# Layer norms and routing exponentials of a two-layer transformer kernel moved from GpSimd to ScalarE, with fillings moved to other steps

## The chip, the cores and the metric

The kernel runs on one core of a Trainium2 chip. The time is device microseconds of one execution. The engines are TensorE (PE in the profile; PEld is its weight load), VectorE (DVE), ScalarE (ACT), GpSimd (POOL) and SyncE (SP), whose queue issues nearly all transfers. Every engine runs its own instruction list in order, and the lists are tied together by semaphores.

## The reference, cut to what matters

Two layers on x of 8 x 128 tokens of width 128. Four sub-layers follow one another, and each adds its result to x: attention 0 (16 heads, 256 keys: 128 of a context and 128 of x), mixture 0 (16 experts, 4 chosen), attention 1 (16 heads, softmax over heads) and mixture 1 (a base MLP and 8 experts, 2 chosen). Ahead of each, and once more inside attention 0, tokens are normalised.

```python
m = mean(x); v = var(x); out = (x - m) / sqrt(v + eps)           # _layernorm, five times per token
scores = softmax(hidden @ router_weight.T + router_bias)          # routing, 16 experts (mixture 0)
topk_w, topk_i = top_k(scores, 4)
glu = gate * sigmoid(gate * 1.702); activated = (up + 1) * glu    # each expert
out = sum(sel * topk_w)
probs = softmax(logits); topw, topi = top_k(probs, 2)             # routing, 8 experts (mixture 1)
```

## The kernel before, in words

The tokens are held as two halves of 4 batches (512 columns each). Attention 0 is 32 steps n (8 head groups by 4 batches), mixture 0 is 32 units u (2 halves by 16 experts), attention 1 is 16 units (half a batch of queries each), and mixture 1 is 54 sub-steps n (2 halves by 9 MLPs by 3 chunks). Products in full precision are done as three passes of split operands (`x_hi`, `x_lo`, `exp_hi`, `exp_lo`); the low parts of the expert weights are made by GpSimd (L476, L533) from the high parts that ScalarE rounds.

The order is written by hand. Each engine has a loop over the same steps, and small pieces of work, the fillings, are hung on steps by the tables `AUX0`, `AUX_F0`, `AUX_A1` and `AUX_F1`: `("turn", i)` transposes a normalised half on TensorE, `("piece1", k)` is a projection piece of attention 1, `("logit", r)` the router product, `("wt", r)` the transposed routing weights. TensorE does a filling at its step, ScalarE and VectorE at the same step or one or two later.

Ten norms (`A0A`, `A0B`, `P0A`, `F0A`, `P0B`, `F0B`, `A1A`, `A1B`, `F1A`, `F1B`; A0, P0, F0, A1, F1 say what the norm feeds, A and B the half) each cover four batches. VectorE takes the statistics (`moments`, L845 to L857). For the first norm ScalarE takes the root and VectorE normalises. For the nine others `norm` on GpSimd does both: a power on 128x4 (L458), then four subtract-and-multiply instructions on 128x128 (L304), each batch then being transposed by TensorE (L1229). The routing exponentials 1 and 3 are a power of e on GpSimd (L472); 0 and 2 run on ScalarE (L625), where the table of activation functions holds Exp in the attention stages, and Gelu or Silu in the mixtures. VectorE waits for the exponential in `route_scores`.

In mixture 0, unit u: ScalarE makes gelu (L725) and the up part (L730), GpSimd clips (L510), VectorE multiplies by the routing row that a transfer has spread over partitions (L1060) and by the clipped part (L1066), and TensorE takes the down product. SP's queue holds, per unit, the weights of unit u + 5, the down weights of u + 2 (after the down product of u) and the routing row of u + 3.

At the start GpSimd clears `q_blk` and both value tensors with three instructions of 128x4096 (L437, L439), while VectorE works on the first norm.

## Time and profile before

| | us |
|---|---|
| median of 3 runs | 485.49 (482.74 to 488.3) |
| profiled execution | 487.12 |
| its span, first to last instruction | 485.3 |
| PE, DVE, POOL, ACT busy | 396.3, 325.5, 296.2, 238.5 |
| mean granted TensorE clock | 0.934 of full speed |

A start time is counted from the first instruction. "Busy" is time in which an engine executes; the granted clock is the share of full speed that TensorE was allowed. A stretch on the time axis and the program: 0 to 23 start, 23 to 131 attention 0, 131 to 260 mixture 0, 260 to 352 attention 1, 352 to 485 mixture 1.

### The profile page before, as it was taken

What the parts mean: (1) busy time and instruction counts of PE and PEld (TensorE: products, weight loads), DVE (VectorE), ACT (ScalarE), POOL (GpSimd) and SP (SyncE); (2) the same over time, 40 slices, a digit from 0 to 9 for tenths busy, and PEclk for the clock granted to TensorE, in tenths of its full rate; (3) what the DMA queues carried; (4) which work ended last, traced back from release to release, by engine and by line L of the source; (5) the groups of instructions that cost most, each with busy time, mean ns of one, the idle gap of its engine ahead of it and who ended that gap; (6) DMA issues with size and microseconds to landing.
All of it is one profiled execution on the core that took longest, in us unless ns stands there. A gap on an engine that the chain in (4) does not pass through costs nothing. (4 is left out here: it accounts for less than half of the span.)

```text
span 485.3 us, 7602 instructions
## 1 busy us (share of the span) xinstructions
PE 396.3 (82%) x2626; PEld 290.1 (60%) x2626; DVE 325.5 (67%) x588; ACT 238.5 (49%) x420; POOL 296.2 (61%) x265
## 2 busy tenths in 40 slices
PE   0799999898896878469993687868789589999995
PEld 0566778575683546346661466656568366777773
DVE  6677766645536543636663648886688399997995
ACT  3446665434554444335662233423366356776662
POOL 9056333545436588745941466978666838865873
PEclk9989999979999889779997779998899979999999
DMA  7300000000043335035457101300132225433322
GB/s 244 97 23 24 22 24 23 23 12 11 16 107 121 84 111 147 19 102 138 138 138 186 44 1 33 86 1 2 28 110 70 68 68 138 130 124 120 103 87 64
DMA packets 29640, 37.45 MB, mean 77 GB/s; under 512 B 3619, under 2 KB 18979, under 8 KB 29603
## 3 DMA queue, kind: packets, MB, share of 16 engines
q1 hardware_dynamic: 29602, 36.97, 26.7%
q8 instruction: 21, 0.34, 0.3%
q14 instruction: 17, 0.13, 0.1%
HBM read 32.11 MB, written 0.66 MB: 68 GB/s over the span
## 5 line engine op out<-in xcount | busy, mean ns | idle before, releaser
L1217 PE MATMUL ps<-x_hi,exp_hi 128*128 128x512 f32 (+1 forms) x172 | 85.0, 494 | 8.0 <-DVE vals L1164 6.9
L485 POOL TENSOR_TENSOR shift<-cst,neg_max 128x512 fp32r<-128x512 f32 x32 | 33.2, 1039 | 63.6 <-DVE neg_max L1005 63.4
L1217 PE MATMUL ps<-x_lo,exp_hi 128*128 128x512 f32 (+1 forms) x172 | 70.8, 412 | 0.0
L1217 PE MATMUL ps<-x_hi,exp_lo 128*128 128x512 f32 (+1 forms) x172 | 70.3, 409 | 0.0
L1170 DVE TENSOR_TENSOR q_blk<-vals,q_blk 128x512 fp32r<-128x512 f32 (+1 forms) x54 | 60.0, 1111 | 5.9 <-ACT q_blk L594 5.8
L677 ACT ACTIVATE room<-ps 128x512 f32<-128x512 f32 x64 | 35.0, 595 | 41.6 <-PE ps L1217 41.4
L1217 PE MATMUL ps<-spare,exp_d 128*128 128x512 f32 x64 | 37.4, 668 | 16.3 <-DVE spare L1066 16.2
L533 POOL TENSOR_TENSOR exp_lo<-exp_f,exp_hi 128x704 fp32r<-128x704 f32 x18 | 31.1, 1726 | 30.7 <-ACT exp_hi L594 30.7
L1217 PE MATMUL ps<-q_blk 128*128 128x512 f32 (+1 forms) x162 | 47.5, 403 | 1.6 <-POOL q_blk L538 1.2
L1217 PEld LDWEIGHTS ps<-x_hi,exp_hi 128*128 128x128 f32 (+1 forms) x172 | 33.2, 193 | 25.1 <-DVE vals L1164 8.6
L805 ACT ACTIVATE spare<-ps 128x512 f32<-128x512 f32 (+1 forms) x54 | 32.0, 593 | 30.4 <-PE ps L1217 28.7
L1005 DVE TENSOR_REDUCE neg_max<-ps 128x2 f32<-128x510 f32 x64 | 40.9, 679 | 8.9 <-PE ps L1217 8.5
L510 POOL TENSOR_SCALAR spare<-room 128x512 f32<-128x512 f32 x32 | 24.5, 765 | 35.8 <-ACT room L730 34.6
L1217 PE MATMUL ps<-q_blk,k_st 128*128 128x512 f32 (+1 forms) x128 | 39.0, 371 | 7.7 <-DMA q_blk<-q_st 7.5
L1217 PEld LDWEIGHTS ps<-x_lo,exp_hi 128*128 128x128 f32 (+1 forms) x172 | 33.3, 194 | 15.2 <-issue 8.0
L594 ACT ACTIVATE exp_hi<-exp_f 128x256 fp32r<-128x256 f32 (+1 forms) x50 | 27.5, 550 | 28.0 <-DMA exp_f<-experts_dram 28.0
L594 ACT ACTIVATE q_blk<-vals 128x512 fp32r<-128x512 f32 (+1 forms) x54 | 33.6, 623 | 13.0 <-DVE vals L1164 13.0
L1164 DVE TENSOR_TENSOR vals<-spare,ps 128x512 f32<-128x512 f32 (+1 forms) x54 | 36.5, 677 | 4.2 <-PE ps L1217 3.8
L1217 PEld LDWEIGHTS ps<-x_hi,exp_lo 128*128 128x128 f32 (+1 forms) x172 | 33.1, 192 | 9.2
L725 ACT ACTIVATE room<-ps,biases 128x512 f32<-128x512 f32 x32 | 21.9, 684 | 31.9 <-DVE spare L1066 25.4
L1060 DVE SCALAR_TENSOR_TENSOR room<-room 128x512 f32<-128x512 f32 x32 | 25.0, 780 | 18.4 <-DMA room<-route 18.4
L1217 PEld LDWEIGHTS ps<-q_blk 128*128 128x128 f32 (+1 forms) x162 | 29.9, 191 | 11.6 <-POOL q_blk L538 3.0
(154 smaller groups left out, 888.0 us busy)
## 6 DMA issues: line engine op xcount, KB each, us to landing
room<-route SPq DMA_DIRECT2D x48, 256.0 KB, 3.6
exp_f<-experts_dram SPq DMA_DIRECT2D x18, 352.0 KB, 4.4
exp_f<-experts_dram SPq DMA_DIRECT2D x32, 128.0 KB, 3.4
exp_d<-experts_dram SPq DMA_DIRECT2D x18, 192.0 KB, 3.9
q_blk<-q_st SPq DMA_DIRECT2D x48, 64.0 KB, 2.1
exp_d<-experts_dram SPq DMA_DIRECT2D x32, 64.0 KB, 1.9
room<-qk_w_dram SPq DMA_DIRECT2D x2, 512.0 KB, 6.3
q_blk<-q_st SPq DMA_DIRECT2D x4, 256.0 KB, 4.8
```

Of the source, the lines that this page charges most:

```text
L485: pool.tensor_tensor(shift[:, n % SH], ident.unsqueeze(1).to_broadcast([P, GH, P]), neg_max[:, n % SH, :].unsqueeze(2).to_broadcast([P, GH ...
L510: pool.tensor_scalar(up_c[:, u % 2, :], up_s[:, u % 2, :], 1.0 + LIMIT, 1.0 - LIMIT, ALU.min, ALU.max).then_inc(ffn[0]["upc"], 1)
L533: pool.tensor_tensor(exp_lo[:, v % 2, :], exp_f[:, v % 2, :], exp_hi[:, v % 2, :].bitcast(F32), ALU.subtract).then_inc(f1["wlo"], 1)
L594: return act.activation(dst, src, ACT.Copy)
L677: act.activation(probs[:, n % 2, c, :], ps[:, 4 + c, :], ACT.Exp, scale=SCALE).then_inc(a0["exp"], 1)
L725: act.activation(glu0[:, u % 2, :], ps[:, u % 2, :], ACT.Gelu_apprx_sigmoid, bias=biases[:, 0, e:e + 1]).then_inc(ffn[0]["glu"], 1)
L805: act.activation(glu1[0:m, n % 4, :], ps[0:m, n % 2, :], ACT.Silu).then_inc(ffn[1]["glu"], 1)
L1005: dve.tensor_reduce(neg_max[:, n % SH, 2 * u:2 * u + 2], ps[:, 2 + u, :].rearrange("p (j k) -> p j k", j=2)[:, :, 1:], AX_X, ALU.max, nega ...
L1060: dve.scalar_tensor_tensor(glu0[:, u % 2, :], glu0[:, u % 2, :], GLU_LIMIT, wbc0[:, u % 3, :], ALU.min, ALU.mult).then_inc(ffn[0]["gw"], 1)
L1164: dve.tensor_tensor(act_f[0:m, n % 4, :], glu1[0:m, n % 4, :], ps[0:m, 2 + n % 2, :], ALU.mult).then_inc(ffn[1]["act"], 1)
L1170: dve.tensor_tensor(act_lo[0:m, n % 4, :], act_f[0:m, n % 4, :], act_hi[0:m, n % 4, :].bitcast(F32), ALU.subtract).then_inc(ffn[1]["alo"], 1)
L1217: return pe.matmul(dst, lhs, rhs, start=start, stop=stop, skip_group_check=True)
```

## The change

- The nine later norms: GpSimd keeps the power on 128x4 and adds one product on 128x4 (`shifted` = minus mean times root); the four instructions on 128x128 go to ScalarE as activations with scale and bias (`normalised`). `moments` stands directly behind the statistics for F0A, F0B and A1A.
- The exponentials 1 and 3 run on ScalarE between two table loads each (Exp, then Gelu or Silu again).
- In mixture 0, SP issues the routing row ahead of the down weights.
- The three long clearings become eight each, of 128x512; ScalarE's queue issues two of the first loads, and the context is loaded in halves; the first pieces of the start are in another order (`PIECES0`, context piece first).
- Fillings change steps in all four tables, and three `moments`, two routing steps of VectorE and four clearings of GpSimd with them.

```diff
@@ -93,24 +93,25 @@
+PIECES0 = [(0, 1), (0, 0), (0, 2)] + [(sg, kind) for sg in range(1, SUPER) for kind in range(3)]
...
-        17: [("gather", 0)], 18: [("gather", 1)], 21: [("turn", P0A)], 23: [("wp", 0)], 25: [("first", 1)],
+        17: [("gather", 0)], 18: [("gather", 1)], 22: [("turn", P0A)], 23: [("wp", 0)], 25: [("first", 1)],
...
-AUX_F0 = {0: [("gather", 2)], 1: [("gather", 3)], 4: [("turn", P0B)], 5: [("wp", 1)], 8: [("turn", F0B)],
-          10: [("logit", 1)], 11: [("piece1", 0)], 12: [("piece1", 1)], 13: [("piece1", 2)], 14: [("wt", 1)],
-          15: [("piece1", 3)], 16: [("piece1", 4)], 17: [("piece1", 5)], 18: [("sum0", 0)], 19: [("piece1", 6)],
-          20: [("piece1", 7)], 21: [("values1", 0)], 22: [("turn", A1A)], 23: [("values1", 1)],
-          24: [("piece1", 8)], 25: [("piece1", 9)], 26: [("piece1", 10)], 27: [("piece1", 11)]}
-AUX_A1 = {-1: [("sum0", 1)], 0: [("turn", A1B)], 1: [("piece1", 12), ("piece1", 13)],
-          2: [("piece1", 14), ("piece1", 15)], 11: [("turn", F1A)], 12: [("logit", 2)], 15: [("wt", 2)]}
+AUX_F0 = {0: [("gather", 2)], 1: [("gather", 3)], 3: [("turn", P0B)], 4: [("wp", 1)], 7: [("turn", F0B)],
+          9: [("logit", 1)], 10: [("piece1", 0)], 11: [("piece1", 1)], 12: [("wt", 1)], 13: [("piece1", 2)],
+          14: [("piece1", 3)], 15: [("piece1", 4)], 16: [("piece1", 5)], 17: [("sum0", 0)], 18: [("piece1", 6)],
+          19: [("piece1", 7)], 20: [("turn", A1A)], 21: [("values1", 0)], 22: [("piece1", 8)], 23: [("piece1", 9)],
+          24: [("piece1", 10)], 25: [("piece1", 11)], 26: [("values1", 1)]}
+AUX_A1 = {-1: [("sum0", 1)], 0: [("turn", A1B)], 2: [("piece1", 12), ("piece1", 13)],
+          3: [("piece1", 14), ("piece1", 15)], 11: [("turn", F1A)], 12: [("logit", 2)], 15: [("wt", 2)]}
...
-    AUX_A1[2 * _b + 3] = AUX_A1.get(2 * _b + 3, []) + [("wo", _b)]
-AUX_F1 = {4: [("turn", F1B)], 7: [("logit", 3)], 14: [("wt", 3)], 33: [("sum1", 0)], SUBS1: [("sum1", 1)]}
+    AUX_A1[2 * _b + 3] = [("wo", _b)] + AUX_A1.get(2 * _b + 3, [])
+AUX_F1 = {3: [("turn", F1B)], 6: [("logit", 3)], 12: [("wt", 3)], 33: [("sum1", 0)], SUBS1: [("sum1", 1)]}
...
@@ -341,10 +336,10 @@
         def _(sp):
...
-                    (resid[:, 0:HB], tokens[:, 0:HB], "x"), (cst[:, 0:C_NEG], consts[:, 0:C_NEG], "cst"),
-                    (qk_f[0], qk_w[:, 0:2], "qk"), (ctx_sb[:], ctx_t, "ctx"),
+                    (resid[:, 0:HB], tokens[:, 0:HB], "x"), (ctx_sb[:, 0:HT], ctx_t[:, 0:HT], "ctx"),
...
-                    (resid[:, HB:], tokens[:, HB:], "x2"), (bp[:], out_bias.to_broadcast([P, D]), "late"),
+                    (ctx_sb[:, HT:], ctx_t[:, HT:], "ctx2"), (resid[:, HB:], tokens[:, HB:], "x2"),
+                    (bp[:], out_bias.to_broadcast([P, D]), "late"),
...
@@ -371,12 +366,12 @@
+                if u + 3 < U0 and not E0 - 3 <= u < E0:
+                    sp.wait_ge(ffn[0]["gw"], u + 1)
+                    weight_row(sp, 0, u + 3, 3)
...
-                if u + 3 < U0 and not E0 - 3 <= u < E0:
-                    sp.wait_ge(ffn[0]["gw"], u + 1)
-                    weight_row(sp, 0, u + 3, 3)
                 if u == E0 - 1:
...
@@ -433,43 +428,43 @@
         def _(pool):
...
+            own.step(pool.memset(ones_but0[:].bitcast(F32), 1.0))
+            own.step(pool.memset(minus_half[:], -0.5))
...
-            pool.memset(q_blk[:, 0:2].bitcast(F32), 0.0).then_inc(ready["blocks"], 1)
+            own.sync()
+            pool.memset(ones_but0[:, 0:1].bitcast(F32), 0.0).then_inc(ready["keys"], 1)
...
-                own.step(pool.memset(v, 0.0))
+                if half == 0:
+                    for g in range(2):
+                        for j in range(GH):
+                            ins = pool.memset(q_blk[:, g, j, :].bitcast(F32), 0.0)
+                    ins.then_inc(ready["blocks"], 1)
+                for c in range(2):
+                    for b in range(HB):
+                        own.step(pool.memset(v[:, c, b], 0.0))
...
-                if half == 0:
-                    pool.tensor_copy(ones_but0[:, 1:P], ones[:, 1:P].bitcast(F32))
-                    pool.memset(ones_but0[:, 0:1].bitcast(F32), 0.0).then_inc(ready["keys"], 1)
-            own.step(pool.memset(minus_half[:], -0.5))
-            own.step(pool.memset(euler[:], math.e))
...
                 for n in range(8 - top):
...
-            def norm(i, src):
+            def root(i):
+                half = half_of(i)
...
-                pool.tensor_tensor(rstd[:, half_of(i)], rvar[:, half_of(i)], minus_half[:], ALU.pow).then_inc(ln["std"], 1)
+                pool.tensor_tensor(rstd[:, half], rvar[:, half], minus_half[:], ALU.pow).then_inc(ln["std"], 1)
...
-                normalised(pool, i, src)
+                pool.tensor_tensor(shifted[:, half], mv[:, half, 0], rstd[:, half], ALU.mult).then_inc(ln["off"], 1)
...
             def add_out_bias(half):
...
-            def exponential(r):
-                e = (E0, E1)[r // 2]
-                pool.wait_ge(route["lmax"], r + 1)
-                pool.tensor_tensor(logit[:, :, 0:e], euler[:, :, 0:e], logit[:, :, 0:e], ALU.pow).then_inc(route["e"], 1)
...
             def low_parts0(u):
...
@@ -497,9 +492,9 @@
                 if n == 22:
-                    norm(P0A, attn_bf)
-                if n == 27:
-                    norm(F0A, resid)
+                    root(P0A)
+                if n == 26:
+                    root(F0A)
...
@@ -511,20 +506,18 @@
-                if u == 4:
-                    norm(P0B, attn_bf)
-                if u == 8:
-                    norm(F0B, resid)
-                if u == 12:
-                    exponential(1)
-                if u in (16, 17, 18, 19):
-                    quarter = u - 16
+                if u == 3:
+                    root(P0B)
+                if u == 6:
+                    root(F0B)
+                if u in (14, 15, 16, 17):
+                    quarter = u - 14
                     if quarter == 0:
...
-                if u == 21:
-                    norm(A1A, resid)
+                if u == 19:
+                    root(A1A)
...
@@ -549,18 +542,18 @@
             for u in range(UNITS):
+                if u == 0:
+                    root(A1B)
...
-                if u == 0:
-                    norm(A1B, resid)
+                if u == 10:
+                    root(F1A)
...
-                if u == 10:
-                    norm(F1A, resid)
...
@@ -575,7 +568,7 @@
-            norm(F1B, resid)
+            root(F1B)
...
@@ -583,8 +576,6 @@
-                if v == 3:
-                    exponential(3)
...
@@ -607,9 +598,9 @@
+                copy(x_hi[:, cols], ps[:, bank, :]).then_inc(ln["xh"], 1)
...
-                copy(x_hi[:, cols], ps[:, bank, :]).then_inc(ln["xh"], 1)
...
             def weights_turned(r, bank):
...
@@ -618,6 +609,13 @@
+            def normalised(i, src):
+                act.wait_ge(ln["off"], i)
+                for b in range(half_of(i).start, half_of(i).stop):
+                    act.activation(xn[:, b, :], src[:, b, :], ACT.Identity, bias=shifted[:, b:b + 1],
+                                   scale=rstd[:, b:b + 1]).then_inc(ln["norm"], 1)
             def exponential(r):
...
@@ -648,21 +646,23 @@
+            act.dma_start(cst[:, 0:C_NEG], consts[:, 0:C_NEG]).then_inc(came["cst"], 16)
+            act.dma_start(qk_f[0], qk_w[:, 0:2]).then_inc(came["qk"], 16)
...
-            act.preload_act_table(ACT.Exp)
-            turned(A0A, 2)
...
+            turned(A0A, 2)
+            act.preload_act_table(ACT.Exp)
...
+            act.wait_ge(ready["vals0"], 1)
+            copy_values(0, 0, 3)
...
-            act.wait_ge(ready["vals0"], 1)
-            copy_values(0, 0, 3)
...
@@ -692,7 +692,14 @@
                 if n == 3:
+                    act.wait_ge(came["ctx2"], 16)
...
+                if n == 4:
+                    normalised(A0B, resid)
+                if n == 21:
+                    normalised(P0A, attn_bf)
+                if n == 25:
+                    normalised(F0A, resid)
                 if n == 7:
...
@@ -731,8 +738,18 @@
-                if u == E0 + 2:
+                if u == E0 + 1:
...
+                if u == 4:
+                    normalised(P0B, attn_bf)
+                if u == 7:
+                    normalised(F0B, resid)
+                if u == 11:
+                    act.preload_act_table(ACT.Exp)
+                    exponential(1)
+                    act.preload_act_table(ACT.Gelu_apprx_sigmoid)
+                if u == 20:
+                    normalised(A1A, resid)
                 for item in AUX_F0.get(u - 2, []):
...
@@ -773,11 +790,14 @@
+            normalised(A1B, resid)
             for u in range(UNITS):
...
+                if u == 10:
+                    normalised(F1A, resid)
                 for item in AUX_A1.get(u, []):
...
@@ -816,6 +836,12 @@
+                if n == 1:
+                    normalised(F1B, resid)
+                if n == 8:
+                    act.preload_act_table(ACT.Exp)
+                    exponential(3)
+                    act.preload_act_table(ACT.Silu)
                 for item in AUX_F1.get(n - 1, []):
...
@@ -863,7 +889,10 @@
             def tokens_low(i, bank=None):
...
-                dve.wait_ge(ln["xh"], to_hi(i))
+                if bank is None:
+                    dve.wait_ge(ln["xf"], to_f(i))
+                else:
+                    dve.wait_ge(ln["xh"], to_hi(i))
...
@@ -1025,6 +1056,7 @@
+                        moments(F0A)
...
                 if n == 5:
...
@@ -1036,8 +1068,6 @@
                 if n == 21:
...
-                if n == 26:
-                    moments(F0A)
                 if n == 30:
...
                 if n == 31:
...
@@ -1082,22 +1112,20 @@
+                        moments(F0B)
...
                     elif kind == "sum0":
...
-                if u == 2:
+                        moments(A1A)
+                if u == 1:
...
-                if u == 6:
-                    moments(F0B)
-                if u == 12:
+                if u == 10:
...
-                if u == 13:
+                if u == 11:
...
-                if u == 19:
-                    moments(A1A)
...
             def head_max(u):
...
@@ -1200,9 +1228,9 @@
-                if n == 11:
+                if n == 9:
...
-                if n == 12:
+                if n == 10:
```

GpSimd in mixture 0 around the norm F0B and exponential 1: `spare` is the clipped part, `exp_lo` the low parts of the weights. Before:

```order
L458 TENSOR_TENSOR rstd<-rvar,minus_half 128x4
L304 TENSOR_SCALAR xn<-resid,mv,rstd 128x128 x4
L510 TENSOR_SCALAR spare<-room 128x512
L476 TENSOR_TENSOR exp_lo<-exp_f,exp_hi 128x256
...
L510 TENSOR_SCALAR spare<-room 128x512
L476 TENSOR_TENSOR exp_lo<-exp_f,exp_hi 128x256
L472 TENSOR_TENSOR logit<-euler,logit 128x64
```

Now:

```order
L505 TENSOR_SCALAR spare<-room 128x512
L471 TENSOR_TENSOR exp_lo<-exp_f,exp_hi 128x256
L459 TENSOR_TENSOR rstd<-rvar,minus_half 128x4
L461 TENSOR_TENSOR shifted<-mv,rstd 128x4
L505 TENSOR_SCALAR spare<-room 128x512
L471 TENSOR_TENSOR exp_lo<-exp_f,exp_hi 128x256
```

The four products on 128x128 and the power on 128x64 are gone from this list.

ScalarE in mixture 0 at unit 11 (`room` is gelu or the up part), in the changed kernel; before, the row `exp_hi` was followed directly by the next `room`:

```order
L732 ACTIVATE room<-ps,biases 128x512
L737 ACTIVATE room<-ps,up_b 128x512
L585 ACTIVATE exp_hi<-exp_f 128x256
L748 ACT_TABLE_LOAD
L623 ACTIVATE logit<-logit 128x64
L750 ACT_TABLE_LOAD
L732 ACTIVATE room<-ps,biases 128x512
```

Two table loads and the exponential now stand between the weights of unit 14 and gelu of unit 12. The exponential waits for the logits of VectorE (`route["lmax"]`).

SP in mixture 0 (`exp_f` and `exp_d` are weights, `room` the routing row). Before:

```order
L311 DMA exp_f<-experts_dram 128x256
L314 DMA exp_d<-experts_dram 128x128
L331 DMA room<-route 128x512
L311 DMA exp_f<-experts_dram 128x256
```

Now:

```order
L306 DMA exp_f<-experts_dram 128x256
L326 DMA room<-route 128x512
L309 DMA exp_d<-experts_dram 128x128
L306 DMA exp_f<-experts_dram 128x256
```

The row waits for the product by the row of its slot, and no longer for the down product that `exp_d` waits for.

## Rows read from the trace of the kernel before

**Rows 1.** The page: busy time with share and instructions; granted clock in 40 slices.

```profile
PE 396.3 (82%) x2626; PEld 290.1 (60%) x2626; DVE 325.5 (67%) x588; ACT 238.5 (49%) x420; POOL 296.2 (61%) x265
PEclk9989999979999889779997779998899979999999
```

**Rows 2.** Waits: engine, line, releaser: us in total, times, longest.

```profile
PE ps L1217 <- DVE spare L1066: 16.2, 8, 7.8
PE ps L1229 <- POOL xn L304: 15.0, 24, 1.8
DVE rmax L894 <- POOL logit L472: 13.8, 2, 7.6
```

**Rows 3.** Stretches: length, busy PE, PEld, DVE, ACT, POOL, then clock, DMA.

```profile
94.00:104.30 10.30, 7.58 (x48) 4.80 (x47) 2.06 (x5) 3.88 (x7) 6.61 (x8) 0.67 0.00 0
115.90:119.60 3.70, 1.36 (x10) 0.70 (x14) 0.14 (x1) 0.69 (x3) 3.60 (x6) 1.00 0.00 0
154.10:162.30 8.20, 5.12 (x14) 3.22 (x14) 1.39 (x2) 3.45 (x6) 7.10 (x9) 0.79 0.28 75
171.60:179.40 7.80, 4.75 (x11) 2.80 (x12) 3.62 (x5) 3.61 (x7) 7.35 (x9) 0.78 0.25 72
192.40:203.20 10.80, 3.02 (x6) 1.80 (x6) 5.90 (x23) 2.57 (x6) 9.53 (x7) 0.69 0.10 30
210.00:220.30 10.30, 6.47 (x19) 4.45 (x19) 5.38 (x8) 3.79 (x7) 2.69 (x3) 0.67 0.38 128
232.00:240.00 8.00, 7.18 (x38) 5.32 (x37) 5.24 (x7) 6.20 (x12) 7.58 (x9) 1.00 0.49 135
274.90:281.40 6.50, 2.90 (x12) 1.52 (x11) 3.61 (x10) 1.02 (x1) 5.66 (x7) 0.76 0.00 0
326.00:333.00 7.00, 4.99 (x50) 3.82 (x49) 2.70 (x5) 2.11 (x3) 6.90 (x8) 0.76 0.00 0
359.80:361.60 1.80, 0.74 (x5) 0.28 (x3) 1.73 (x2) 0.49 (x1) 1.72 (x2) 1.00 0.00 0
382.60:394.40 11.80, 4.91 (x12) 3.37 (x12) 6.52 (x25) 2.46 (x5) 6.66 (x2) 0.71 0.00 0
```

**Rows 4.** Timeline of the start: start, us, engine, line, instruction [idle before].

```profile
4.35 3.51 POOL L439 MEMSET vals<- 128x4096 f32 x1
4.71 3.18 DVE L848 TENSOR_SCALAR mv<-mv 128x4 f32<-128x4 f32 x1
18.70 20.98 SPq L363 DMA_DIRECT2D q_blk<-q_st  x12
22.84 0.74 PE L1217 MATMUL ps<-k_st,q_blk 128*128 128x256 f32 x4
```

**Rows 5.** The tile `xn`: duration ns min, median, max, first and last start.

```profile
L304 DVE TENSOR_SCALAR xn<-resid,mv,rstd x4: 337/1920/3616, 8.6 to 12.5; 128x128 f32<-128x128 f32 x4
```

**Rows 6.** GpSimd by line and shape: busy us, mean ns, idle before.

```profile
L472 POOL TENSOR_TENSOR logit<-euler,logit 128x64 f32<-128x64 f32 x1 | 11.0, 11017 | 0.0
L458 POOL TENSOR_TENSOR rstd<-rvar,minus_half 128x4 f32<-128x4 f32 x9 | 10.2, 1130 | 5.5 <-DVE rvar L857 5.5
L472 POOL TENSOR_TENSOR logit<-euler,logit 128x32 f32<-128x32 f32 x1 | 5.4, 5447 | 0.0
```

**Rows 7.** ScalarE by line and shape, same columns.

```profile
L594 ACT ACTIVATE heads<-ps 128x128 f32<-128x128 f32 x8 | 2.2, 278 | 13.5 <-PE ps L1217 13.5
```

**Rows 8.** Timeline of ScalarE around its last table load.

```profile
340.22 1.28 ACT L795 ACT_TABLE_LOAD   x1
341.73 0.28 ACT L594 ACTIVATE heads<-ps 128x128 f32<-128x128 f32 x1 [0.23 <-PE ps L1217]
```

**Rows 9.** Timeline of VectorE in mixture 0: moments of P0B (first, last); row wait.

```profile
149.16 0.16 DVE L845 TENSOR_TENSOR mv<-stats 128x8 f32<-128x8 f32 x1
149.78 0.17 DVE L857 TENSOR_TENSOR rvar<-mv 128x4 f32<-128x4 f32 x1
...
213.47 0.69 DVE L1060 SCALAR_TENSOR_TENSOR room<-room 128x512 f32<-128x512 f32 x1 [8.24 <-DMA room<-route]
```

40 lines of the change are left out of this document (19 added, 21 removed).

## The prediction

> **What bounds the kernel now.** I read the page first. TensorE is busy for 82% of the span, no other engine for more than 67% [rows 1]. So the kernel is bound by TensorE, and what can be won is time in which TensorE stands still or runs slow. The clock line says that the second is there: 12 of its 40 slices stand at 8 or below [rows 1]. Then the waits: three places give the releasers that this change touches. TensorE waited 15.0 us in 24 transposes for `xn` of GpSimd, VectorE 13.8 us in two waits for the power on `logit`, and TensorE 7.8 us in one wait for VectorE's `spare` [rows 2]. Last, a table of stretches around each of these places [rows 3]. Its columns PE and PEclk give two prices: length minus PE busy is time that TensorE stood still, and length times (1 - clock) is what the lower level of the clock (1.2 instead of 2.4 GHz) took at most, if TensorE had work throughout. In each of these rows the clock fell after TensorE had stood still. At those rows GpSimd is busy for nearly the whole stretch (3.60 of 3.70 us at 115.9), so it is the engine that is waited for.
>
> **What the change takes away, place by place.** I take the still time, and of the clock's price only the part in which TensorE was busy.
>
> - P0A (94.0): still 10.30 - 7.58 = 2.7 us; clock 10.3 x 0.33 = 3.4 at most, taken as 2.6, because the fall starts within the still time. 5.3 us.
> - F0A (115.9): still 3.70 - 1.36 = 2.3, clock 1.00. I take 2.2.
> - P0B (154.1): still 3.1, clock 1.7, together 4.8. Two things are given back. `moments` now stands ahead of the product that TensorE waits for, and it took from 149.16 to 149.95, 0.8 us [rows 9]. And TensorE's transposes stand at unit 3, ScalarE's four activations at its unit 4, for which I take one ScalarE norm, 4 x 0.28 = 1.1 us [rows 7]. 2.9 us.
> - F0B (171.6): still 3.05, clock 1.7, less 0.8 for `moments`. 3.9 us.
> - Exponential 1 (192.4): still 7.8, clock 3.3 at most, taken as 1.5. The power on 128x64 takes 11.0 us on GpSimd [rows 6], and clipped parts and low weights of all later units queue behind it.
> - A1A (232.0): still 8.00 - 7.18 = 0.8 us.
> - A1B (274.9): still 3.6. The power (1.13 us, [rows 6]) stays ahead of it, partly beside other work of TensorE, and ScalarE's four activations, 1.1 us, are new. 2.5 us, and nothing for the clock, since TensorE still stands for a while.
> - F1A (326.0): still 2.0, clock 1.7 at most; 3.2 us.
> - F1B (359.8): still 1.1; 1.0 us.
> - Exponential 3 (382.6): still 6.9, clock 3.4 at most, taken as 2.4. The power on 128x32 takes 5.4 us [rows 6].
>
> **What it adds.** ScalarE, busy for 49% [rows 1], gets 36 activations of 128x128. The nearest row is 278 ns for one from PSUM [rows 7], so 1.1 us a norm, nine times 10 us, beside TensorE. GpSimd gets nine products on 128x4, each bounded above by the power on the same shape (1.13 us, [rows 6]) and below by nothing; I take 0.2, since the VectorE instructions of that size in [rows 9] take 0.17. Each exponential puts two table loads of 1.28 us [rows 8] and the exponential itself, 2.8 us together, into ScalarE's queue. Behind them wait gelu (or silu) of the next unit, and VectorE stands in `route_scores` or in the low parts until ScalarE is through. Bounds: 0, if ScalarE is a unit ahead, and all of 2.8 plus a wait for weights of unit 14. I take 3.0 for exponential 1, which stands behind that wait, and 2.0 for exponential 3. That leaves 7.8 + 1.5 - 3.0 = 6.3 and 6.9 + 2.4 - 2.0 = 7.3 us.
>
> A row weighs on this price: after the load at 340.22 ended (341.50), ScalarE's next activation started at 341.73, and that 0.23 us is put down to TensorE [rows 8]. So a load costs its 1.28 us and nothing behind it.
> The Trainium skill (ScalarE: Activation LUTs, What ACT_TABLE_LOAD costs) gives 1283 ns for the load and some 1380 ns of drain for every switch. By that, the four loads would cost 5.5 us more, an estimate from that page.
>
> **The start.** GpSimd's clearing of 128x4096 holds VectorE's small TENSOR_SCALAR for 3.18 us: it begins at 4.71 and ends with the clearing at 7.86 [rows 4]. The four normalising instructions take 337 ns at least, and 3616 at most [rows 5]; the first starts at 8.6, and the last began at 12.5. Free, the four would end 12.8 - 8.6 - 1.35 = 2.9 us earlier, and the moments 2.9 earlier: 5.8 us at most. Cut into eight, one clearing takes 3.51 / 8 = 0.44 us, and if each of seven instructions waits for one, 3.1 us go back: 2.7. But the first query piece is now made second, and `q_st` goes out to `q_blk` by a transfer from 18.70 on; the first scores at 22.84 wait for it [rows 4], and they also need the weights. Bounds 1.0 and 5.8; I take 3.5.
> On those weights: before, one queue issued every first load. The Trainium skill (Trainium Kernel Development and Optimization, Key Constraints) says that issuing from several engines only saves issue time, as all transfers share 16 engines. By that the second queue brings under 1 us, and the start would win 2.7 instead of 3.5.
>
> **What I cost at nothing.** The routing row ahead of the down weights: the long wait for a row, 8.24 us at 213.47 [rows 9], is at the change of halves, where SP still issues the new routing weights behind the down product of unit 15; 3.8 us of still time and 3.4 of clock at 210.0 stay [rows 3]. The other rows come earlier, hidden by TensorE's own work. If TensorE becomes that much faster, this is late next. Moved pieces of attention 1 are the same work in other units. `x_hi` ahead of `x_f` is 0.6 us at most, in the shadow of TensorE.
>
> **The sum.** 3.5 + 5.3 + 2.2 + 2.9 + 3.9 + 6.3 + 0.8 + 2.5 + 3.2 + 1.0 + 7.3 = 38.9 us. I take 2 off for ScalarE being late where it now has most to do. 37 us from the profiled execution's 487.1 gives 450. That execution lies 1.6 above the median of three (485.5), less than their spread of 5.6, so I leave it at 450.
>
> **Rivals.**
>
> - *ScalarE's queue becomes the wait.* ScalarE does things in order, and each norm now also waits there for GpSimd's root. Against it: ScalarE's 49%. For it: in mixture 0 VectorE, GpSimd and ScalarE form one ring. If each of the ten places gives back another 1.3 us, the time is 463. Chance 0.17.
> - *The clock does not come back.* The places' clock terms are 2.6 + 1.7 + 1.7 + 1.5 + 1.2 + 2.4 = 11.1 us. If shorter still times of TensorE remain at those places and the clock still falls, 461. For it: of the rows, the one at 232.0 kept 1.00 with 0.8 us still, the one at 115.9 with 2.3, against the one at 171.6, which lost it with 3.05 [rows 3]. Chance 0.12.
> - *A switch of tables costs twice its row*, 5.5 us more: 455.5. The load in [rows 8] speaks against it. Chance 0.05.
>   This is the drain of the Trainium skill (ScalarE: Activation LUTs, What ACT_TABLE_LOAD costs).
> - *Slower than before.* One mechanism: `normalised` stands in ScalarE's list ahead of the next exponentials or gelu. If GpSimd reaches the root only after the work that itself waits for those activations, ScalarE, VectorE and TensorE all stand for most of a step. It decides at 4.7 us a place: nine places times 4.7 are 42, more than the 38.9 won and 1% on top comes at 4.9. At 5.3 us, the time is 496. Against it: `root` stands a unit ahead of `normalised` at P0B, F0B and A1A, and GpSimd is far from busy there once its products are gone. Chance 0.03.
> - *No difference*: all places hidden behind the row wait and the like, 486. Chance 0.02.
>
> The likeliest case, 0.61, is 450, with 443 to 457 its own range. Its ends: the start at 1.0, both exponentials costing a whole load more, and on the other side the clock's full price. The range with the rivals at 455 to 463 reaches from 440 to 464. A measurement of this kernel tells 1% (4.9 us) from no change: faster 0.95, same 0.02, slower 0.03.
>
> **What would show it.** Transposes of `xn` without waits for GpSimd, and the releaser ScalarE at A1B, P0B alone, under 1.5 us each. TensorE still for at most 3 us around each pair of table loads. The clock's low stretches at P0A, F0B and both exponentials gone, those at the start, at the change of halves and at the entry to attention 1 still there. VectorE's moments at the start under 1.5 us, the first scores near 19. GpSimd busy some 45 us less: 32 of products and 16 of powers, with small products added. I am wrong if ScalarE's idle time ends on GpSimd's root for more than 2 us a place, if exponential 1 still shows TensorE still for over 4 us, or if the span of attention 0 does not fall by at least 9 us (start, P0A, F0A).

## The result

| | time before, us | time, us | ratio of the runs | stands for |
|---|---|---|---|---|
| the change | 486.89, median of 4 | 444.25, median of 4 (441.87 to 447.58) | 0.9155 [0.9051, 0.9259] | 42.6 us less |
| its profiled execution | 487.12 | 447.58 | | 39.5 us less |

The forecast was 450, from 440 to 464. To see where the time came from, I cut the span at four points that every kernel here has: TensorE's first scores, and ScalarE's loads of the gelu table (end of attention 0), of the exp table at the end of mixture 0, and of the silu table (end of attention 1). The loads in the kernel before and in the changed one (start, length; that of silu in the kernel before is in [rows 8]); mixture 1 ends with the span, at 485.3 and 445.8 us:

```profile
133.17 1.28 ACT L705 ACT_TABLE_LOAD   x1
257.94 1.28 ACT L746 ACT_TABLE_LOAD   x1
```

```profile
120.60 1.28 ACT L712 ACT_TABLE_LOAD   x1
229.73 1.28 ACT L763 ACT_TABLE_LOAD   x1
307.52 1.28 ACT L815 ACT_TABLE_LOAD   x1
```

| stage (from one profiled execution each) | before | after | less | the prediction's terms |
|---|---|---|---|---|
| start, to the first scores | 22.84 | 19.27 | 3.6 | 3.5 |
| attention 0 | 110.3 | 101.3 | 9.0 | 7.5 (P0A, F0A) |
| mixture 0 | 124.8 | 109.1 | 15.6 | 13.9 (P0B, F0B, exponential 1, A1A) |
| attention 1 | 82.3 | 77.8 | 4.5 | 5.7 (A1B, F1A) |
| mixture 1 | 145.1 | 138.3 | 6.8 | 8.3 (F1B, exponential 3) |

All five stages agree to 2 us. What made the gain is another matter, and the experiments below show that it was in part not what I named. How far one execution can be trusted: the kernels e3 and e4 below have the changed kernel's program from attention 0 on, and their mixture 0 takes 106.5 and 106.8 instead of 109.1 us, their attention 1 76.3 and 77.1 instead of 77.8. Differences of single stages under some 2.6 us stand on little.

### The profile page after: what moved, and what is told of

It is laid out like the page before. It is cut to its first block, busy times and chain, and to the rows that moved or that the text cites. A ratio compares the mean times of both kernels' runs of the same rounds, so it can differ in the third digit from the quotient of the medians.

```text
span 445.8 us, 7639 instructions
## 1 busy us (share of the span) xinstructions
PE 388.6 (87%) x2626; PEld 288.4 (65%) x2626; DVE 316.9 (71%) x588; ACT 255.7 (57%) x462; POOL 249.5 (56%) x256
## 4 chain that ended last, share of the span: by engine, by line
PE 27%; POOL 10%; DVE 8%; issue 5%; ACT 2%; DMA 2%; SPq 1%; POOLq 0%; DVEq 0%; ACTq 0%
PE ps L1245 26%; POOL x_f L569 3%; POOL q_blk L531 2%; POOL exp_lo L526 2%; DMA q_blk<-q_st 2%; POOL room L553 1%; DVE q_blk L1198 1%; DVE hrec L1159 1%; DVE hmax L1136 1%; POOL room L540 1%; ACT xn L616 1%; DVE q_st L1084 1%; SPq L400 1%; ACT q_blk L585 1%; SPq L385 1%
## 5 line engine op out<-in xcount | busy, mean ns | idle before, releaser
L1245 PE MATMUL ps<-x_hi,exp_hi 128*128 128x512 f32 (+1 forms) x172 | 82.2, 478 | 1.2 <-DVE vals L1192 1.0
L1245 PE MATMUL ps<-x_lo,exp_hi 128*128 128x512 f32 (+1 forms) x172 | 69.2, 402 | 0.0
L1198 DVE TENSOR_TENSOR q_blk<-vals,q_blk 128x512 fp32r<-128x512 f32 (+1 forms) x54 | 62.0, 1148 | 9.1 <-ACT q_blk L585 8.9
L505 POOL TENSOR_SCALAR spare<-room 128x512 f32<-128x512 f32 x32 | 23.3, 728 | 46.5 <-ACT room L737 46.1
L1245 PE MATMUL ps<-q_blk,k_st 128*128 128x512 f32 (+1 forms) x128 | 39.0, 372 | 10.2 <-DMA q_blk<-q_st 10.0
L1245 PE MATMUL ps<-spare,exp_d 128*128 128x512 f32 x64 | 36.2, 651 | 10.4 <-DVE spare L1096 10.4
L1245 PEld LDWEIGHTS ps<-x_hi,exp_hi 128*128 128x128 f32 (+1 forms) x172 | 32.0, 186 | 17.3 <-issue 7.2
L1245 PEld LDWEIGHTS ps<-x_lo,exp_hi 128*128 128x128 f32 (+1 forms) x172 | 32.2, 187 | 14.5 <-issue 7.5
L1245 PEld LDWEIGHTS ps<-x_hi,exp_lo 128*128 128x128 f32 (+1 forms) x172 | 32.0, 186 | 8.8
L553 POOL TENSOR_TENSOR room<-room,hrec 128x512 f32<-128x512 f32 x16 | 27.8, 1740 | 14.9 <-DVE hrec L1159 14.9
L1090 DVE SCALAR_TENSOR_TENSOR room<-room 128x512 f32<-128x512 f32 x32 | 23.8, 743 | 14.2 <-ACT room L732 7.1
```

The source lines that it names most:

```text
L505: pool.tensor_scalar(up_c[:, u % 2, :], up_s[:, u % 2, :], 1.0 + LIMIT, 1.0 - LIMIT, ALU.min, ALU.max).then_inc(ffn[0]["upc"], 1)
L553: pool.tensor_tensor(mine, mine, hrec[:, u % 2, :].unsqueeze(1).to_broadcast([P, POOL_HEADS, UQ]), ALU.mult).then_inc(a1["wtp"], 1)
L1090: dve.scalar_tensor_tensor(glu0[:, u % 2, :], glu0[:, u % 2, :], GLU_LIMIT, wbc0[:, u % 3, :], ALU.min, ALU.mult).then_inc(ffn[0]["gw"], 1)
L1198: dve.tensor_tensor(act_lo[0:m, n % 4, :], act_f[0:m, n % 4, :], act_hi[0:m, n % 4, :].bitcast(F32), ALU.subtract).then_inc(ffn[1]["alo"], 1)
L1245: return pe.matmul(dst, lhs, rhs, start=start, stop=stop, skip_group_check=True)
```

## The profile after

The page, as in [rows 1]: TensorE is busy for 87% instead of 82%, GpSimd 46.7 us less, ScalarE 17 us more.

```profile
PE 388.6 (87%) x2626; PEld 288.4 (65%) x2626; DVE 316.9 (71%) x588; ACT 255.7 (57%) x462; POOL 249.5 (56%) x256
PEclk9979999999999899979996887999999899999997
```

The waits, against [rows 2]. TensorE waits for no product of GpSimd any more, and VectorE hardly for an exponential. What is left is TensorE's waits for VectorE's `spare` (10.4 instead of 16.2 us) and waits on a transfer. The longest of these were there before, as the lines further down and [rows 9] show; of the three `q_blk` waits two are new, 1.51 us at the first scores and 2.67 in attention 1:

```profile
PE ps L1245 <- DMA q_blk<-q_st: 11.5, 3, 7.3
PE ps L1245 <- DVE spare L1096: 10.4, 6, 3.9
DVE room L1090 <- DMA room<-route: 7.1, 1, 7.1
ACT xn L616 <- POOL shifted L461: 2.8, 1, 2.8
PEld ps L1257 <- ACT xn L616: 1.2, 5, 0.2
DVE rmax L923 <- ACT logit L623: 0.9, 2, 0.7
```

Stretches around the places of [rows 3], with the same columns: P0A, F0A, P0B, F0B, exponential 1, change of halves, entry to attention 1, A1B, F1A, exponential 3.

```profile
84.98:95.28 10.30, 10.30 (x106) 7.52 (x105) 7.04 (x17) 7.92 (x17) 6.18 (x7) 1.00 0.10 25
107.00:110.70 3.70, 3.70 (x46) 2.96 (x46) 2.08 (x4) 2.51 (x5) 1.05 (x2) 1.00 0.00 0
136.10:141.00 4.90, 3.59 (x13) 2.22 (x14) 3.60 (x6) 3.70 (x9) 3.93 (x4) 1.00 0.48 121
144.00:150.00 6.00, 3.68 (x13) 2.07 (x12) 5.63 (x16) 1.94 (x5) 3.26 (x5) 1.00 0.43 113
162.00:175.00 13.00, 11.54 (x44) 7.66 (x42) 11.49 (x29) 10.41 (x19) 6.25 (x8) 1.00 0.43 125
184.40:195.00 10.60, 6.73 (x16) 4.28 (x16) 5.29 (x10) 3.73 (x7) 3.03 (x4) 0.68 0.49 155
230.70:242.00 11.30, 3.98 (x13) 2.88 (x12) 2.79 (x3) 0.50 (x2) 0.00 (x0) 0.70 0.65 163
245.50:250.00 4.50, 3.33 (x16) 2.17 (x15) 3.38 (x7) 2.77 (x6) 4.02 (x4) 0.88 0.00 0
296.00:302.00 6.00, 5.36 (x96) 4.71 (x94) 5.53 (x10) 4.24 (x10) 5.43 (x5) 1.00 0.02 5
340.00:352.00 12.00, 8.96 (x33) 5.68 (x32) 9.78 (x29) 7.33 (x13) 5.48 (x4) 0.97 0.22 79
```

In the first row TensorE is busy all the time at the upper clock, where it stood for 2.7 us and ran at 0.67 before. At exponential 1 it stands for 13.00 - 11.54 = 1.5 us instead of 7.8. The change of halves is as it was (3.9 us still at 0.68, against 3.8 at 0.67). So is the wait at the entry to attention 1, before and now:

```profile
267.13 2.05 PE L1217 MATMUL ps<-q_blk,k_st 128*128 128x256 f32 x8 [7.53 <-DMA q_blk<-q_st]
```

```profile
238.02 2.05 PE L1245 MATMUL ps<-q_blk,k_st 128*128 128x256 f32 x8 [7.32 <-DMA q_blk<-q_st]
```

ScalarE around exponential 1, and its products (duration min, median, max):

```profile
162.51 1.28 ACT L748 ACT_TABLE_LOAD   x1
163.80 0.26 ACT L623 ACTIVATE logit<-logit 128x64 f32<-128x64 f32 x1
164.08 1.28 ACT L750 ACT_TABLE_LOAD   x1
165.37 0.69 ACT L732 ACTIVATE room<-ps,biases 128x512 f32<-128x512 f32 x1
```

```profile
L616 ACT ACTIVATE xn<-resid,shifted,rstd x28: 478/483/494, 38.6 to 322.2; 128x128 f32<-128x128 f32 x28
```

The exponential starts 0.01 us after the first load ended, and gelu 0.01 us after the second: a switch costs its 1.28 us and no more here. The rival with a cost behind each load falls.
The Trainium skill (ScalarE: Activation LUTs, What ACT_TABLE_LOAD costs) has a drain of some 1380 ns in every switch; these rows do not show it.

The start, against [rows 4] and [rows 5]: VectorE's small instruction takes 0.27 instead of 3.18 us, the first scores come at 19.27.

```profile
5.62 0.27 DVE L874 TENSOR_SCALAR mv<-mv 128x4 f32<-128x4 f32 x1
19.27 0.71 PE L1245 MATMUL ps<-k_st,q_blk 128*128 128x256 f32 x4 [1.51 <-DMA q_blk<-q_st]
```

## The experiments

Twelve kernels in three groups (e1 to e4, e5 to e8, e9 to e12), each group on one chip beside the kernel before, which took 487.5, 487.05 and 487.45 us. The time is the median of four executions (ten for e11), the ratio is to the kernel before of the same group. Stage lengths come from the one profiled execution of each, cut as above:

| kernel | time | ratio | first scores | att. 0 | mix. 0 | att. 1 | mix. 1 |
|---|---|---|---|---|---|---|---|
| before | 486.9 | 1 | 22.8 | 110.3 | 124.8 | 82.3 | 145.1 |
| the change | 444.25 | 0.9155 | 19.3 | 101.3 | 109.1 | 77.8 | 138.3 |
| e1_exp_back | 454.3 | 0.932 [0.9294, 0.9345] | 19.5 | 101.5 | 114.8 | 75.5 | 141.1 |
| e2_norms_back | 443.55 | 0.9102 [0.9067, 0.9136] | 18.4 | 100.4 | 107.9 | 79.0 | 136.8 |
| e3_whole_memsets | 448.72 | 0.9195 [0.9165, 0.9226] | 22.8 | 101.0 | 106.5 | 76.3 | 138.4 |
| e4_one_queue | 443.13 | 0.9082 [0.9052, 0.9112] | 19.4 | 101.3 | 106.8 | 77.1 | 137.7 |
| e5_places_back | 461.22 | 0.9438 [0.9359, 0.9517] | 18.5 | 105.1 | 110.9 | 82.3 | 137.4 |
| e6_places_and_norms_back | 457.84 | 0.9398 [0.9341, 0.9455] | 24.5 | 105.1 | 110.1 | 79.0 | 139.2 |
| e7_row_behind_down | 455.39 | 0.9352 [0.9302, 0.9401] | 24.4 | 101.5 | 111.2 | 79.3 | 137.9 |
| e8_all_three | 438.24 | 0.8996 [0.8942, 0.905] | 24.4 | 101.5 | 100.9 | 73.0 | 137.9 |
| e9_norms_back_subtract | 454.14 | 0.9352 [0.9277, 0.9428] | 23.9 | 103.2 | 108.2 | 83.2 | 138.0 |
| e10_before_add | 469.83 | 0.9661 [0.9611, 0.9711] | 24.1 | 104.2 | 119.8 | 78.4 | 142.2 |
| e11_before_row_ahead | 482.56 | 0.9926 [0.9889, 0.9962] | 23.3 | 110.4 | 120.4 | 81.6 | 143.5 |
| e12_best | 431.36 | 0.8873 [0.8817, 0.893] | 18.7 | 101.3 | 100.2 | 72.0 | 137.8 |

In e1, e2 and e4 to e9 as in the changed kernel GpSimd and VectorE have the same work at the start, and yet the first scores come either at 18.4 to 19.5 or at 23.9 to 24.5 us. That is a finding of its own (last section); until then read the stages beside the times. Where a time is compared below, a start that came late in the profiled execution may or may not be in the median.

### e1: the exponentials on GpSimd again

```diff
-                if u == 11:                       # ScalarE
-                    act.preload_act_table(ACT.Exp)
-                    exponential(1)
-                    act.preload_act_table(ACT.Gelu_apprx_sigmoid)
+                if u == 10:                       # GpSimd: pow(euler, logit)
+                    exponential(1)
...
+                if v == 2:
+                    exponential(3)
```

> The changed kernel, but both routing exponentials are GpSimd's power on a tile of e again, issued at the unit in which VectorE waits for them (GpSimd u = 10 and v = 2); ScalarE's four table loads and two exponentials go. Theory of the prediction: the two terms come back, 6.3 + 7.3 = 13.6 us, and the time is 444.3 + 13.6 = 457.9. VectorE waits for the power twice, some 6 to 7 us each, and TensorE stands still for about 7 us at each place. Second theory: ScalarE's side costs next to nothing at exponential 1 (the trace of the changed kernel shows VectorE waiting 0.23 us for it), so my 3.0 for it was too dear and 16.4 us come back: 460.7. Third: the long wait for a routing row (7.09 us) that follows 20 us after exponential 1 takes up part of the delay, so that under 10 us come back: below 454.

It took 454.3, 10 us more than the changed kernel. Beside the mean of the other three kernels of its group (e2, e3, e4: mixture 0 at 107.1, mixture 1 at 137.6, attention 1 at 77.5) mixture 0 is 7.7 longer and mixture 1 3.5, and attention 1 is 2.0 shorter. The waits:

```profile
DVE rmax L927 <- POOL logit L469: 16.0, 2, 9.7
174.30 2.05 PE L1249 MATMUL ps<-spare,exp_d 128*128 128x512 f32 x2 [8.82 <-DVE spare L1100]
352.82 0.80 PE L1249 MATMUL ps<-x_hi,exp_hi 128*128 128x512 f32 x1 [5.46 <-DVE vals L1196]
```

The mechanism is the predicted one: VectorE waits for the power, and TensorE for VectorE. The size was 10 instead of 13.6. The third theory (a later wait takes up part of the delay, below 454) had the size nearly right, not the place: the row's wait at the change of halves is 7.2 us, as in the changed kernel. In attention 1 TensorE's wait for `q_blk` of batch 4 is 2.04 instead of 2.67 us, which is 0.6 of the 2.0; where the rest comes from stays open.

### e2, e9: the norms on GpSimd again, at the new places

```diff
-                pool.tensor_tensor(shifted[:, half], mv[:, half, 0], rstd[:, half], ALU.mult)...
+                for b in range(half.start, half.stop):
+                    pool.tensor_scalar(xn[:, b, :], src[:, b, :], mv[:, b, 0:1], rstd[:, b:b + 1], ALU.add,
+                                       ALU.mult).then_inc(ln["norm"], 1)
...
-                if u == 4:                        # ScalarE: this and eight like it
-                    normalised(P0B, attn_bf)
```

> The changed kernel, but the products of nine norms are GpSimd's tensor_scalar again (root and four products in one piece, at the places where the changed kernel has the root); ScalarE's 36 activations go, and so do nine small products. Everything else, places included, stays. Theory of the prediction: P0A 5.3, F0A 2.2, P0B 2.9, F0B 3.9, A1A 0.8, A1B 2.5, F1A 3.2, F1B 1.0 come back, 21.8 us in all, 466.1. Second theory: the earlier places do half of it, because GpSimd now starts a unit sooner and the four products lie beside TensorE's work: 11 us, 455. Third: the waits come back but the clock stays up: 21.8 less the clock terms 2.6 + 1.7 + 1.7 + 1.2 = 14.6, 459.

443.55: no difference from 444.25 that these runs can tell, and none of the three theories (466, 455, 459). TensorE's weight loads waited for GpSimd's `xn` 1.7 us in 5 waits, its transposes 0.5 us in one. So with this instruction GpSimd does as well as ScalarE. But the trace shows that my edit had undone less than I thought, since the changed kernel keeps the mean negated and I had written add. Products of GpSimd in the kernel before, in e2, in e9 (duration min, median, max):

```profile
L304 POOL TENSOR_SCALAR xn<-resid,mv,rstd x28: 787/792/1696, 35.1 to 359.0; 128x128 f32<-128x128 f32 x28
```

```profile
L462 POOL TENSOR_SCALAR xn<-resid,mv,rstd x28: 440/448/1384, 30.5 to 321.4; 128x128 f32<-128x128 f32 x28
```

```profile
L462 POOL TENSOR_SCALAR xn<-resid,mv,rstd x28: 792/800/1696, 36.8 to 335.4; 128x128 f32<-128x128 f32 x28
```

The same instruction of the same size took 792 ns with subtract and multiply and 448 with add and multiply. e9 is e2 with this alone put back:

```diff
-                chain.step(dve.tensor_scalar(mean, mean, 0.5 if i == A0A else -0.5, None, ALU.mult))
+                chain.step(dve.tensor_scalar(mean, mean, 0.5, None, ALU.mult))
...
-                    pool.tensor_scalar(..., ALU.add, ALU.mult)
+                    pool.tensor_scalar(..., ALU.subtract, ALU.mult)
```

> As e2 (products of nine norms on GpSimd, new places), but with the operations of the kernel before, subtract and multiply, where e2 had add and multiply (of the negated mean). In the traces one product of 128x128 on GpSimd took 790 ns in the kernel before and 448 ns in e2, so e2 undid less than it was to. Here a norm takes 1.36 us longer on GpSimd again. First theory (the new places have slack enough for either): 443 to 446, attention 0 (from the first scores to the load of the gelu table) within 1 us of 101.3 us, and the engine of the products is worth nothing. Second theory (slack for 1.8 us of products, not for 3.2): attention 0 at 103 to 106 us, the time at 450 to 456, with TensorE's transposes waiting for GpSimd one by one. Third, the prediction's terms whole: 466.

454.14, and the second theory holds in size: the stages are 2.8, 0.3, 4.3 and 1.2 us longer than in e2, 8.6 in all (the other 5.5 us of its profiled span are the start). This, and not e2, is the exact undoing of the products' move at the new places: against the changed kernel itself the time is 9.9 us longer, and the stages 6.0 in all. So taking GpSimd's subtract-and-multiply away was worth something, as predicted. That it went to another engine was not what it took. The place that it hits most is not the one I expected: in attention 1 GpSimd's norm F1A holds its products of the heads, and TensorE waits 3.28 us for them at 306.80.

```profile
306.80 0.65 PE L1230 MATMUL ps<-room,vals 128*32 128x64 f32 x32 [3.28 <-POOL room L555]
```

### e10: the kernel before with add for subtract

```diff
-                chain.step(dve.tensor_scalar(mean, mean, 0.5, None, ALU.mult))
+                chain.step(dve.tensor_scalar(mean, mean, 0.5 if i == A0A else -0.5, None, ALU.mult))
...
-                eng.tensor_scalar(..., ALU.subtract, ALU.mult)
+                eng.tensor_scalar(..., ALU.subtract if i == A0A else ALU.add, ALU.mult)
```

> The kernel before with one thing changed: VectorE's moments give the negated mean, and GpSimd's products add it instead of subtracting the mean. First theory: a product takes 448 instead of 790 ns, a norm 1.36 us less, and TensorE waits that much less at eight places; with what the clock gives back at P0A and F0A that makes 10 to 15 us, 472 to 477. Second theory: TensorE's waits are set by the power and the moments ahead of the products, so only the last product counts: 0.34 at eight places, 3 us, 484. Third, the other way: the longer products only filled a wait that ends elsewhere, no difference, 487.

469.83, 17.6 us less, more than the first theory's upper end: a sign and an operation, which are no part of the change, bring two fifths of what the whole change does. Its four stages are 6.1, 5.0, 3.9 and 2.9 shorter. TensorE's waits for `xn` fell from 15.0 us in 24 [rows 2] to 4.6 in 6, and the weight loads still waited 5.3:

```profile
PEld ps L1229 <- POOL xn L304: 5.3, 17, 0.7
PE ps L1229 <- POOL xn L304: 4.6, 6, 1.4
```

At P0A, TensorE is busy 8.98 of 10.30 us at a clock of 0.83, between the 7.58 at 0.67 of [rows 3] and the whole stretch at 1.00 of the changed kernel:

```profile
92.90:103.20 10.30, 8.98 (x62) 6.17 (x62) 4.11 (x7) 5.22 (x9) 5.64 (x9) 0.83 0.00 0
```

### e5, e6: the old places

Both put the tables AUX0, AUX_F0 and AUX_F1, the moments, roots and route_scores, and with them the places of exponentials 1 and 3, back where the kernel before had them, for instance:

```diff
-AUX_F1 = {3: [("turn", F1B)], 6: [("logit", 3)], 12: [("wt", 3)], ...
+AUX_F1 = {4: [("turn", F1B)], 7: [("logit", 3)], 14: [("wt", 3)], ...
...
                         statistics(resid, range(HB))
-                        moments(F0A)
...
-                if u == 3:
-                    root(P0B)
+                if u == 4:
+                    root(P0B)
```

e5 leaves the products on ScalarE, e6 has them on GpSimd with add.

> The changed kernel, but the places of eight norms, of the second and fourth exponential and of the fillings of mixture 0 are those of the kernel before (the tables AUX0, AUX_F0, AUX_F1, VectorE's moments and route_scores, GpSimd's roots); the products stay on ScalarE, whose activations move with them. It is read with e2 (products on GpSimd, new places: 443.6) and with e6 (products on GpSimd, old places). Theory of the prediction (who normalises decides): no more than 3 us slower than the changed kernel, 444 to 447. Second theory, formed on e2 (where it stands decides): most of the 21.8 us of the norms' terms come back though ScalarE does the products, 458 to 466. Third: either is enough alone, so that this one is at 444 to 448 and only e6 is slow.

> As e5, and GpSimd does the products too. Theory of the prediction: the norms' terms come back, 21.8 us on 444.3: 466, with TensorE waiting 12 to 15 us in the transposes of xn again. Second theory (places decide): the same 466, and e5 close to it. Third (either is enough): 466 with e5 at 444 to 448. If this one is under 452, neither made the gain, and it lies in what no kernel has undone so far (the order in SP's queue, x_hi ahead of x_f).

461.22 and 457.84. ScalarE is no better than GpSimd's add at the old places either: attention 0 is 105.1 us in both, mixture 0 110.9 and 110.1, and in attention 1 ScalarE is the slower one (82.3 and 79.0). Their intervals overlap. So ScalarE gains nothing over GpSimd's add in either pair; the second theory of e5 holds. e6 missed the 466 of all its theories by 8 us: they had priced the dear product, and it has the cheap one. Against e2, e6 is 4.7, 2.2, 0.0 and 2.4 us longer in its stages, 9.3 in all, and e5 against the changed kernel 9.3 too (3.8, 1.8, 4.5 and 0.9 less): that is what the places, of norms and exponentials together, are worth when a norm is already cheap. With ScalarE at the old places its queue is what stands, for GpSimd's root:

```profile
ACT xn L616 <- POOL shifted L461: 11.0, 6, 3.7
```

That is the wait that I had given to the rival "ScalarE's queue"; the new places reduce it to one of 2.8 us.

### e7, e11: the routing row behind the down weights

```diff
-                if u + 3 < U0 and not E0 - 3 <= u < E0:
-                    sp.wait_ge(ffn[0]["gw"], u + 1)
-                    weight_row(sp, 0, u + 3, 3)
                 if u + 2 < U0:
                     sp.wait_ge(ffn[0]["down"], u + 1)
                     down0_w(sp, u + 2)
+                if u + 3 < U0 and not E0 - 3 <= u < E0:
+                    sp.wait_ge(ffn[0]["gw"], u + 1)
+                    weight_row(sp, 0, u + 3, 3)
```

e7 does this to the changed kernel; e11 does the opposite to the kernel before.

> The changed kernel, but SP issues the routing row of unit u + 3 behind the down weights of u + 2 again, as the kernel before did. Theory of the prediction (costed at nothing): the row comes later but lies in TensorE's shadow, 443 to 446. Second theory: in a mixture that now runs without stalls the later row holds VectorE by up to 0.5 us in some of 27 units, 5 us or more: 449 and above, with the waits of VectorE for a row in the trace.

> The kernel before, with SP's routing row of unit u + 3 ahead of the down weights of u + 2, and nothing else. The prediction costed this at nothing. e7 took it back on the changed kernel, and mixture 0 (between the loads of the gelu and the second exp table) came out at 111.2 us against 106.5 to 109.1 in four kernels with the row ahead. First theory: it is worth the same here, mixture 0 at 120 to 123 instead of 124.8 us, 482 to 485. Second theory: here GpSimd's norms and power hold the units longer than a late row does, so it is worth nothing: 486 to 488.

e11 took 482.56 (ratio 0.9926 [0.9889, 0.9962]), 4.9 us less than before (1.9 to 5.4 by the interval), and mixture 0 went from 124.8 to 120.4, as its first theory said. e7 took 455.39, 11.1 more than the changed kernel, which is its second theory, but how much of it is the row is less clear: in the profiled executions it is 8.5 more, and 5.2 of that is the start. Its mixture 0 is 111.2, against 109.1 in the changed kernel and 107.1 in the mean of e2 to e4. VectorE's waits for a row in the kernel before, in e11 and in e7:

```profile
DVE room L1060 <- DMA room<-route: 18.4, 7, 8.2
```

```profile
DVE room L1060 <- DMA room<-route: 8.6, 1, 8.6
```

```profile
DVE room L1090 <- DMA room<-route: 9.8, 4, 6.2
```

I had read the one longest wait of 8.24 us and left the other six, 10.2 us together. By the program, a row behind the down weights is issued only when the unit's down product is done. With it ahead, ScalarE's waits for the gate weights, which stand in the same queue, fell too: 28.0 us in the kernel before and 12.8 in e11, 18.6 in e7 and 9.4 in the changed kernel. That they are late because the row is, is my reading; no run separates them.

### e3, e4: the start

```diff
-                    for g in range(2):            # e3
-                        for j in range(GH):
-                            ins = pool.memset(q_blk[:, g, j, :].bitcast(F32), 0.0)
-                    ins.then_inc(ready["blocks"], 1)
+                    pool.memset(q_blk[:, 0:2].bitcast(F32), 0.0).then_inc(ready["blocks"], 1)
-                for c in range(2):
-                    for b in range(HB):
-                        own.step(pool.memset(v[:, c, b], 0.0))
+                own.step(pool.memset(v, 0.0))
...
-            act.dma_start(cst[:, 0:C_NEG], consts[:, 0:C_NEG]).then_inc(came["cst"], 16)   # e4
-            act.dma_start(qk_f[0], qk_w[:, 0:2]).then_inc(came["qk"], 16)
```

> The changed kernel, but GpSimd clears q_blk and the two value tiles in one instruction each instead of eight. Theory of the prediction: VectorE's small instruction between two statistics is held for some 3 us again, so the first scores come 2.7 to 3.5 us later (at 22 to 22.8 us of the span instead of 19.3), and the time is 447 to 448. Second theory: the start is bound by the arrival of the first loads and by the 1.5 us wait for q_blk, so that the held instruction moves the first scores by less than 1.5 us: 444 to 445.5.

> The changed kernel, but SP issues the constants and the first weights too, second and third in its list, where ScalarE issued them. By the rule of the Trainium skill that several issuing engines save issue time alone, the first scores move by under 1 us, and no difference in the time can be measured. Second theory: the tokens land first instead of beside the others (in the changed kernel they landed 0.9 us later than before), VectorE's statistics start at 3.5 instead of 4.4 us, and the first scores come up to 0.9 us sooner. Third: the context and the weights land later, ScalarE's rounding of the weights and the first pieces with it, and the first scores come 1 to 2 us later.

e3: 448.72, the first scores 3.5 us later, VectorE's instruction held for 2.71 us. The first theory holds, though the time is 0.7 us above its range. e4: 443.13, the first scores at 19.44 instead of 19.27. The tokens landed 0.7 us sooner, and VectorE's instruction was held for 0.97 instead of 0.27 us. The second issuing queue brought nothing that can be measured, as its first theory said.
The Trainium skill (Trainium Kernel Development and Optimization, Key Constraints) says that several issuing engines save issue time alone, and this run agrees.

### e8, e12: three waits taken out

e8 lets SP send the routing weights out at u = 12, as soon as they exist, fills `q_blk` for attention 1 at u = 27 instead of 29 (the expectation miscounts these units as 11, 25 and 27), and has the last four query pieces at units 1 and 2:

```diff
-                if u + 3 < U0 and not E0 - 3 <= u < E0:
+                if u == E0 - 3:
+                    sp.wait_ge(ffn[0]["wtd"], 32)
+                if u + 3 < U0:
...
-                if u == E0 - 1:
-                    route_out(sp, 0, 1)
-                    for r in range(E0, E0 + 3):
-                        sp.wait_ge(ffn[0]["gw"], r - 2)
-                        weight_row(sp, 0, r, 3)
-                if u == U0 - 3:
+                if u == E0 - 4:
+                    route_out(sp, 0, 1)
+                if u == U0 - 5:
...
-0: [("turn", A1B)], 2: [("piece1", 12), ("piece1", 13)],
-          3: [("piece1", 14), ("piece1", 15)],
+0: [("turn", A1B)], 1: [("piece1", 12), ("piece1", 13)],
+          2: [("piece1", 14), ("piece1", 15)],
```

> A version that is meant to beat the changed kernel, with three edits of order on it. The new routing weights leave for memory at u = 11 and SP waits for that only ahead of the row of unit 15, so the wait of 7.09 us at the change of halves goes: TensorE stood still for 3.9 us there and ran at 1.2 GHz for 6.8 us after it, 3.9 + 3.4 at most. q_blk for attention 1 is filled from u = 25 on instead of 27, 7 us sooner, against a wait of 7.32 us and 6.8 us at 1.2 GHz: 7.3 + 3.4 at most. The last four query pieces of attention 1 stand at units 1 and 2 again: a wait of 2.67 us and its 6.8 us at the lower clock go, 2.7 + 3.4 at most. Sum of the still times alone 13.9: 430; with the clock's whole price 24.1: 420. I expect 428. Second theory: the transfers take the bandwidth from the experts' weights and only move the waits: 438 or more.

438.24: 6.0 less than the changed kernel, though its start was the late one. Mixture 0 is 100.9 and attention 1 73.0 us, 8.2 and 4.8 less, so the waits did not merely move, though the time is that of the second theory (438 or more). What kept it from the 428 that I expected is the start (5.2) and a new wait. SP issued the four pieces of `q_blk` from 222.95 to 226.69, and the last down weights of the mixture, which were needed sooner, only from 227.96:

```profile
231.92 2.07 PE L1246 MATMUL ps<-spare,exp_d 128*128 128x512 f32 x2 [4.90 <-DMA exp_d<-experts_dram]
```

e12 sends them one by one, and keeps GpSimd's clearing away from VectorE at the start:

```diff
-                if u == U0 - 5:
+                if U0 - 6 <= u <= U0 - 4:
...
-                    for j in range(GH):
+                    for j in ((0,), (1,), (2, 3))[u - (U0 - 6)]:
...
-                if half == 0:
+                if half == 1:
+                    pool.wait_ge(ln["norm"], HB)
```

> e8 with two more edits. At the start GpSimd clears the first value tile, then waits for the four normalised tiles, and clears q_blk and the second value tile only then, so that nothing of it lies beside VectorE's small instructions: in the traces so far these were held for 0.27, 0.99, 2.95, 2.98 and 3.00 us in kernels with the same eight clearings, and the first scores came at 19.3 or at 24.4 us. I expect the first scores at 18.3 to 19.3 us. And the filling of q_blk for attention 1 goes out one piece in a unit from u = 26 on, behind the down weights, because in e8 its four pieces in a row made TensorE wait 4.90 us for down weights: mixture 0 at 94 to 98 us instead of 100.9. Sum: 438.2 - 5.2 - 5 = 428. Second theory: the last piece is late instead, TensorE waits 2 to 4 us for q_blk, and the time is 431 to 434.

431.36, the fastest of all, 11.3% under before, its interval clear of the changed kernel's. The first scores came at 18.69. Between the expected 428 and the second theory's 431 to 434 the time is the second's, but not by its wait: it had 2 to 4 us for `q_blk`, and what is left is 2.37 us for down weights and 0.96 for `q_blk`. My figure for mixture 0 (94 to 98) missed, because that wait lies behind the load that ends the stage: it was never in the 100.9.

```profile
223.31 1.12 PE L1248 MATMUL ps<-spare,exp_d 128*128 128x512 f32 x2 [2.37 <-DMA exp_d<-experts_dram]
225.39 2.04 PE L1248 MATMUL ps<-q_blk,k_st 128*128 128x256 f32 x8 [0.96 <-DMA q_blk<-q_st]
```

## Why the prediction was right, and where only its sum was

**The time** was right: 37 us were forecast, 39.5 came in the profiled execution, 42.6 in the medians. Most of it is method: TensorE's still time and clock in each place can be read without knowing which cure will work. Part of it is luck: the exponentials brought 3.6 us less than their terms (e1), and the row, costed at nothing, 4.9 (e11). Mixture 0 shows it: if 4.4 of its 15.6 us are the row's, its terms of 13.9 brought some 11.2 (an estimate). The 2 us taken off for a late ScalarE made the sum 37 where the terms had 38.9, and that nearer to the 39.5.

Some readings of the recorded text were off without moving the sum. Not every row of [rows 3] has a fallen clock: those at 115.9, 232.0 and 359.8 stand at 1.00. GpSimd is not busy nearly throughout in all of them (6.61 of 10.30 us at P0A, 6.66 of 11.80 at exponential 3). And the ends named for the likeliest case add up to some 446 and 455, not 443 and 457.

**P0A, F0A, P0B, F0B, A1B, F1A, F1B: the waits went, but not because the work changed engine.** I wrote that TensorE waits for GpSimd, which is so, and that the products' leaving GpSimd wins the time. In the form that they had they did cost: put back with subtract, they take 8.6 us of the stages against e2, 6.0 against the changed kernel (e9). But leaving GpSimd was not needed: a shorter product was. ScalarE's takes 483 ns and GpSimd's with add 448, against 792, and either does as well as the other (e2 against the change, e5 against e6). And a second part, which had no term of its own, is the new places: 9.3 us beside a cheap product. No run has the dear product and the old places together with the rest of the change, so the 21.8 us of these terms were never undone whole. If the two add, they are 9.3 + 8.6 = 17.9, or 9.3 + 17.6 = 26.9 with the price of the product at the old places (e10); both are estimates. In the kernel before, the four products took 3.12 us at P0A; what I should have asked is what a product of 128x128 has to cost, since VectorE's took 337 ns at least with the same two operations [rows 5].

**An activation of `xn`** was taken at 278 ns from a PSUM row of the same size; it took 483. A norm takes 1.64 us of ScalarE instead of 1.1. It costs nothing, since ScalarE is at 57%. The small product was taken at 0.2, and its median is 0.20.

**Exponential 1 and 3** were taken at 13.6 together; e1 gives 10. The cost on ScalarE was too dear (VectorE waited 0.9 us in two waits, not 3.0 and 2.0), and what the stalls were worth was less than their length: TensorE's two longest waits in e1 are 8.82 and 5.46 us, and the two mixtures 7.7 and 3.5 longer.

**The row ahead of the down weights, costed at nothing,** is a wrong step. It is worth 4.9 us (e11). The cover that I named, TensorE's own work, was not there: VectorE stood for the row in six more units of mixture 0.

**The moved pieces, costed at nothing too,** cost something: with the last query pieces one unit later TensorE waited 2.67 us for `q_blk` at 274.65, a wait that neither the kernel before nor e8 has, and its clock stood at the lower level from 272.8 to 279.6. With them back and the entry earlier, e8's attention 1 is 4.8 us shorter. How much of that each of the two edits brought was not tried apart.

```profile
274.65 1.19 PE L1245 MATMUL ps<-q_blk,k_st 128*128 128x256 f32 x4 [2.67 <-DMA q_blk<-q_st]
```

**The start** was taken at 3.5 and was 3.6, and e3 puts 3.5 on the pieces. But it is a matter of luck, as the last section shows.

**What would show it.** GpSimd 45 us less: 46.7. No transpose of `xn` waited for ScalarE (its weight loads 1.2 us in five waits), and TensorE was still for 1.3 us in the stretch of P0B and 1.2 in that of A1B. But the stretch of P0B starts within a longer wait, 1.96 us, which like that at F0B is for VectorE's `spare`:

```profile
137.35 1.10 PE L1245 MATMUL ps<-spare,exp_d 128*128 128x512 f32 x2 [1.96 <-DVE spare L1096]
148.53 1.10 PE L1245 MATMUL ps<-spare,exp_d 128*128 128x512 f32 x2 [2.32 <-DVE spare L1096]
```

Exponentials under 3 us still: 1.5 and 3.0. Attention 0 with the start 12.6 instead of at least 9. The clock: the low stretches at P0A and exponential 1 went, those at the change of halves and the entry stayed. One sign of being wrong did come, at one place: at A1B ScalarE stood 2.80 us for GpSimd's root, where I had put 2 as the limit. It cost little: in those 2.80 us TensorE was busy for 1.34, and its waits there, 0.62 and 0.93 us, are put down to GpSimd's `room` and VectorE's `hmax`.

```profile
247.23 1.65 ACT L616 ACTIVATE xn<-resid,shifted,rstd 128x128 f32<-128x128 f32 x4 [2.80 <-POOL shifted L461]
```

Missed: F0B still shows 2.3 us still (VectorE's moments, 145.68 to 147.00, ahead of the product, as I had subtracted) with the lower level from 150.0 on for 3.4 us, exponential 3 one from 351.3 on, and attention 1 had two new ones.

## What to carry to other kernels

A sum that comes out right says nothing about its causes: undo each part alone, and look whether the undone part is the old one in every operand. Before a product moves to another engine, try its other operations and its place a unit earlier, since the engine may not be what it lacks. And read a line of waits by its total and its count: seven waits of 18.4 us with one of 8.2 leave six others that nobody explained.

## What the runs showed of the hardware that I had not expected

**GpSimd's TENSOR_SCALAR depends on its operations.** 128x128 in fp32 took 792 ns with subtract and multiply (kernel before, e9) and 448 with add and multiply (e2; 451 in e10). The bf16 source made no difference (790 and 448). Which part of subtract it is, and whether a lone subtract is as slow, was not tried.

**Clearing in pieces does not reliably free VectorE.** GpSimd clears eight times 128x512 back to back in the changed kernel, e1, e2 and e4 to e9, and VectorE's TENSOR_SCALAR on 128x4 comes within 1 us of the start of the second set. It was held for 0.21 to 0.99 us in the change, e1, e2, e4 and e5, and for 2.95 to 3.24 us in e6 to e9. The change and e7 differ only in SP's order in mixture 0, long after the start. The chip does not tell the two cases apart: e5 (0.26 us) ran on the same one as e6 to e8. In e7:

```profile
4.88 3.76 POOL L444 MEMSET vals<- 128x512 f32 x8
```

```profile
5.72 2.95 DVE L874 TENSOR_SCALAR mv<-mv 128x4 f32<-128x4 f32 x1
```

It ended at 8.67, with the last of the eight clearings (8.64), after six others had ended while it stood. In the changed kernel it got in after 0.27 us, and the eight clearings took 4.09 instead of 3.76 us. The first scores come 5 to 6 us later with it (24.4), later than before (22.84), and the four products that follow take 4.70 us instead of 2.43.
The Trainium skill (SBUF — State Buffer, Who interferes with whom) says that VectorE in a two-port mode and GpSimd lock each other out for a whole instruction. The single clearing of [rows 4] agrees with that, as VectorE's instruction ended with it; which mode VectorE was in, no row shows.
Why VectorE was passed over at the ends of six clearings in e7 and not in the changed kernel stays open.
What helped was order and not size: in e12 GpSimd waits for the normalised tiles before its second set, and VectorE was held for 0.26 us, in the one execution that was profiled.

What stays open: whether this differs from one execution of a kernel to the next. Each kernel has one profile, and the times don't show the start. e5 hints at it: the profiled execution, with its first scores at 18.5, took 456.1 us, and its others 460.8 and more. The changed kernel speaks against it: its profiled execution has the early start and is the slowest of the four (447.58).
